# A graph network's second node stage in units of four tiles, with the third layer's neighbour product in it

## The chip, the cores and the metric

The kernel runs on one core of one Trainium2 chip. The metric is the device time of one execution in microseconds; the median of three runs is given.

## The reference, cut to what matters

Four graph layers follow one another over 6250 nodes of 256 features and 100000 edges. Each adds its result to its input and normalises the rows. The second and the third are:

```python
# second layer: x, edges src -> tgt
agg = segment_sum(proj[src] * attn[:, :, None], tgt)        # attention sums
h_local = layer_norm(elu(agg + x + gat_b), ln_local_g, ln_local_b)
h_attn = layer_norm(x + y[inv], ln_global_g, ln_global_b)   # y: a scan over the sorted nodes
gate = sigmoid(h_local @ wl.T + h_attn @ wg.T)
h = gate * h_local + (1.0 - gate) * h_attn
ff = relu(h @ ff1_w.T + ff1_b) @ ff2_w.T + ff2_b
x = layernorm(x + layer_norm(h + ff, ln2_g, ln2_b))
# third layer: mean of the neighbours beside the node itself
h_neigh = segment_sum(x[src], dst) / maximum(counts, 1.0)[:, None]
x = layernorm(x + concatenate((x, h_neigh), axis=1) @ W_left + b_left + x @ W_right)
```

`W_left` is 512 x 256; its lower half multiplies `h_neigh`. All is float32.

## The kernel before, in words

The nodes lie in T = 49 tiles of 128 (P) rows of D = 256 columns; KD = 2 blocks of 128 columns make a row. `xr` (the layer's input and residual) and `acc` (the sums of an edge pass, later the rows of the next table) stay in SBUF for all tiles. A layer is an edge pass (`edge_pass`), which gathers rows of a table in DRAM by an edge's source and adds them up in `acc`, then `denominators`, then a node stage, which works on all tiles and writes the next table. `program` (L2077) calls them in turn; each stage is a `Stage` with its own buffers and semaphores, and ends with all engines done. In a stage each engine runs its own list of instructions, in the order in which its function (`sync`, `gpsimd`, `scalar`, `tensor`, `vector`) issues them; what crosses engines waits on semaphores. `Chain` links instructions of one engine that depend on one another.

**The second layer's node stage**, `layer1_nodes` (L1628), takes G = 7 tiles at a time, NG = 7 groups, in a loop on each engine (`Fori`): what `begin` issues for the next group stands inside `end` of the group before. `Group` (L898) holds what groups share: `stats` (L917, L920: mean and variance of each row, on VectorE), `root` (L929, ScalarE's `Sqrt`), `scale` (L936 to L945, the normalisation on VectorE, then gain and shift over the whole group), `transposes` (L951), `evacuate` (L956), `product` (L962). A group gathers its rows of `y_seq` by GpSimd (L1680) with indices that ScalarE copies first (L1686). VectorE makes the sums' quotient, residual, bias and elu (from L1773 on; ScalarE's `Exp` is L1695) and two norms; TensorE turns both results and multiplies them by `wl` and `wg`; ScalarE's `Sigmoid` (L1704) is the gate. VectorE blends (from L1790), TensorE turns `h` (after L1799) and makes the feed-forward: `ff1` in four slabs of 128 columns (L1758), ScalarE's `Relu` (`feed`, L1691), `ff2` (L962); VectorE adds it (L1804), the bias (L1806), normalises with gain and shift, adds the residual and normalises again into `xr`. SP stores each group of `xr` to `tab2` (L1671).

**The third layer's node stage**, `layer2_nodes` (L1881), goes by `SUBS`, pairs of tiles with one single at a group's end, PER = 4 a group and 28 in all. A `Product` (L1022) turns a pair's rows (`turn`, L1038), moves them (`move`, L1048), multiplies (`make`, L1060) and, for the next table, evacuates (`take`, L1066). There are two of them: `sage` multiplies `acc` by the lower half of `W_left`, and VectorE adds that, divided by the counts, to `xr` (L1936); the other multiplies the normalised `xr` by the next layer's weights, 264 columns, and its rows go to `acc` and `tab3`. `split_rows` (L1084) then copies `es`. The upper half of `W_left` and `W_right` are worked off beside the edge pass between the two stages (`SageBeside`, L1825) and lie in `xr` by then.

The first layer's node stage (`layer0_nodes`, L1089) adds (L1149), normalises, projects and stores in the same way, without a first product; the last one (`layer3_end`, L2017) adds the quotient by tile (L2060) and normalises on ScalarE (L2040). The second layer's scan (`mamba`) has `Exp`, `Ln` and `Exp` one after another on ScalarE (L1409 to L1413), recorded at its helper's line L1362.

Of the kernel before, what the change touches and what calls it, by code (L numbers as in the profile page):

```python
# [6 lines left out]
I32 = mybir.dt.int32  # L7
# [31 lines left out]
G = 7  # L39
# [1588 lines left out]
def layer1_nodes(nc, c, acc, xr, rden, rank_i, y_seq, w, table):  # L1628
# [4 lines left out]
    with Stage(nc, "node1") as st:  # L1633
        grp = Group(nc, c, st)
# [4 lines left out]
        names = ("gat_b", "ln_local_g", "ln_local_b", "ln_global_g", "ln_global_b", "ff2_b", "ln2_g", "ln2_b")  # L1639
        v = {n: st.sb(n, [P, D]) for n in names}  # L1640
        ridx = st.sb("ridx", [P, G], I32)
        a, hl, yg, gate, h = (st.sb(x, [P, G, D]) for x in ("a", "hl", "yg", "gate", "h"))
        lT, gT, rT = st.sb("lT", [P, KD, G, P]), st.sb("gT", [P, KD, G, P]), st.sb("rT", [P, MF, G, P])
        (weights, staged, go, y_got, chain, neg, pos_, var, rooted, hl_set, hg_set, turned, moved, gated, gate_set, h_set,
         f_made, f_set, ff_made, ff_taken, out_set, kept) = (st.sem(x) for x in (
             "weights", "staged", "go", "y_got", "chain", "neg", "pos", "var", "rooted", "hl_set", "hg_set", "turned",
             "moved", "gated", "gate_set", "h_set", "f_made", "f_set", "ff_made", "ff_taken", "out_set", "kept"))

        def hidden(m):

            return grp.pT[:, :, :, :].rearrange("p (u g) k n -> p u (g k) n", u=2)[:, m % 2, 0:G, :]

        def pipeline(engine, begin, end):

            begin(0)
            with engine.Fori(0, NG - 1) as it:
                end(it, lambda: begin(it + 1))
            end(NG - 1, None)

        with nc.Block() as block:  # L1660
            @block.sync
            def _(sp):
                for dst, src in ((wl[:, :, :], halves_of(w["wlT"])), (wg[:, :, :], halves_of(w["wgT"])),
                                 (f1[:, :, :], halves_of(w["ff1_wT"])), (f2[:, :, :], w["ff2_wT"].rearrange("(k p) n -> p k n", p=P))):
                    sp.dma_start(dst, src).then_inc(weights, 16)
                sp.dma_start(f1b[:, :], w["ff1_b"].rearrange("(k p) -> p k", p=P), allow_slow_non_contiguous=True).then_inc(weights, 16)
                for n in names:
                    sp.dma_start(v[n][:, :], row_bc(w[n])).then_inc(weights, 16)
                with sp.Fori(0, NG) as it:
                    wait_alone(sp, st.passed, out_set, it * G + G)  # L1670
                    sp.dma_start(tiles_of(table)[:, bass.ts(it, G), :], xr[:, bass.ts(it, G), :]).then_inc(kept, 16)  # L1671
                sp.wait_ge(kept, 16 * NG)

            @block.gpsimd
            def _(pool):
                with pool.Fori(0, NG) as it:
                    pool.wait_ge(staged, it + 1)
                    pool.sem_inc(go, 1)
                    for i in range(G):
                        pool.indirect_dma_start(out=yg[:, i, :], out_offset=None, in_=y_seq,  # L1680
                                                in_offset=bass.IndirectOffsetOnAxis(ap=ridx[:, i:i + 1], axis=0)).then_inc(y_got, 16)

            @block.scalar
            def _(act):
                def stage_index(i):
                    act.activation(ridx[:, :], rank_i[:, bass.ts(i, G)], ACT.Copy).then_inc(staged, 1)  # L1686
# [10 lines left out]
                def begin(i, between=None):  # L1697
# [3 lines left out]
                    if between:  # L1701
                        between()
# [473 lines left out]
```

## Time and profile before

| | us |
|---|---|
| median of 3 runs (lowest, highest) | 8769.81 (8768.77, 8776.59) |
| profiled execution | 8779.48 |
| its span | 8777.8 |
| second layer's node stage, from 4665.6 to 5235.5 of the span | 569.9 |
| third layer's node stage, from 6295.7 to 6493.2 | 197.5 |

The page gives each engine's busy time over the whole span, `busy us (share of the span) xinstructions`:

```profile
PE 5217.7 (59%) x16913; PEld 3418.7 (39%) x16914; DVE 5857.5 (67%) x11845; ACT 3431.2 (39%) x10745; POOL 5893.3 (67%) x5946
```

PE is TensorE, PEld its weight loads, DVE VectorE, ACT ScalarE, POOL GpSimd. These shares are means over stages of different kinds; the edge passes fill most of the span. The rows further down are of single stages.

### The profile page before, as it was taken

What the parts mean: (1) busy time and instruction counts of PE and PEld (TensorE: products, weight loads), DVE (VectorE), ACT (ScalarE), POOL (GpSimd) and SP (SyncE); (2) the same over time, 40 slices, a digit from 0 to 9 for tenths busy, and PEclk for the clock granted to TensorE, in tenths of its full rate; (3) what the DMA queues carried; (4) which work ended last, traced back from release to release, by engine and by line L of the source; (5) the groups of instructions that cost most, each with busy time, mean ns of one, the idle gap of its engine ahead of it and who ended that gap; (6) DMA issues with size and microseconds to landing.
All of it is one profiled execution on the core that took longest, in us unless ns stands there. A gap on an engine that the chain in (4) does not pass through costs nothing. (4 is left out here: it accounts for less than half of the span.)

```text
span 8777.8 us, 111367 instructions
## 1 busy us (share of the span) xinstructions
PE 5217.7 (59%) x16913; PEld 3418.7 (39%) x16914; DVE 5857.5 (67%) x11845; ACT 3431.2 (39%) x10745; POOL 5893.3 (67%) x5946
## 2 busy tenths in 40 slices
PE   0033155656576776577775656666667777677775
PEld 0021044445232333344443444444445444445443
DVE  9989644445699999766666864444446666655556
ACT  0001033333444444588883210000048888533333
POOL 4777777776788888577772117777427777377775
PEclk9999977777777777777777878778877777777777
DMA  1021133333100000344551003333225555354444
GB/s 31 1 20 39 50 105 105 105 105 111 41 10 10 14 10 8 92 133 132 132 132 51 25 29 105 105 105 105 75 80 133 133 133 133 93 134 131 130 130 118
DMA packets 383968, 731.14 MB, mean 83 GB/s; under 512 B 137089, under 2 KB 205074, under 8 KB 383186
## 3 DMA queue, kind: packets, MB, share of 16 engines
q0 software_dynamic: 254432, 564.71, 24.1%
q1 hardware_dynamic: 129394, 164.96, 6.7%
q14 instruction: 106, 0.87, 0.0%
q8 instruction: 36, 0.59, 0.0%
HBM read 672.47 MB, written 56.81 MB: 83 GB/s over the span
## 5 line engine op out<-in xcount | busy, mean ns | idle before, releaser
L730 POOL DMA_INDIRECT pass_g<-tab,pass_stage x3328 | 3167.6, 952 | 1190.8 <-issue 1009.7
L751 PE MATMUL pass_agg<-pass_msg,pass_oh 128*128 128x260 f32 (+2 forms) x6656 | 2519.5, 545 | 725.9 <-ACT pass_msg L692 521.6
L813 DVE TENSOR_TENSOR acc<-acc,pass_agg 128x260 f32 (+2 forms) x4160 | 1762.8, 424 | 1528.5 <-PE pass_agg L751 1090.4
L751 PEld LDWEIGHTS pass_agg<-pass_msg,pass_oh 128*128 128x128 f32 x6656 | 1711.0, 273 | 1409.4 <-ACT pass_msg L692 483.7
L692 ACT ACTIVATE pass_msg<-pass_g,pass_msg 128x64 f32<-128x64 f32 (+1 forms) x7488 | 1954.0, 351 | 10.1
L161 POOL DMA_INDIRECT by_dst<-mamba_spay,mamba_sidx x782 | 1022.3, 1307 | 255.4 <-issue 228.0
L730 POOL DMA_INDIRECT pass_g<-table,pass_stage x832 | 786.6, 945 | 269.2 <-issue 253.1
L199 POOL DMA_INDIRECT by_src<-place_spay,place_sidx x782 | 750.5, 960 | 309.8 <-issue 237.8
L751 PE MATMUL pass_agg<-pass_g,pass_oh 128*128 128x258 f32 x1664 | 562.2, 510 | 402.0 <-DMA pass_g<-tab,pass_stage 381.8
L739 PE MATMUL pass_ed<-pass_edb,pass_ohT 128*128 x2520 | 340.8, 185 | 772.7 <-issue 679.0
L1274 PE MATMUL mamba_pY<-mamba_hC,ident 128*128 128x448 f32 x896 | 535.2, 733 | 352.4 <-DVE mamba_hC L1564 352.3
L751 PEld LDWEIGHTS pass_agg<-pass_g,pass_oh 128*128 128x128 f32 x1664 | 425.5, 263 | 534.5 <-issue 439.1
L739 PEld LDWEIGHTS pass_ed<-pass_edb,pass_ohT 128*128 128x128 bf16 x2520 | 247.8, 98 | 989.6 <-issue 924.2
L692 ACT ACTIVATE pass_msg<-pass_g,e_src_weight 128x256 f32<-128x256 f32 x832 | 343.2, 494 | 667.7 <-DMA pass_g<-table,pass_stage 667.7
L787 DVE TENSOR_TENSOR pass_oh<-pass_iota,e_local 128x1024 f32<-128x1024 f32 x424 | 516.5, 1219 | 8.2 <-issue 0.5
L1555 DVE TENSOR_TENSOR_SCAN mamba_h<-mamba_dA,mamba_last_h,mamba_dB 128x448 f32<-128x448 f32 x448 | 490.9, 1139 | 11.0 <-issue 11.0
L792 DVE TENSOR_SCALAR pass_ohT<-pass_row,pass_number 128x1024 bf16<-128x1024 bf16 x318 | 162.6, 511 | 501.8 <-issue 498.3
L671 ACT ACTIVATE pass_stage<-e_index 128x8 int32 (+1 forms) x416 | 85.4, 208 | 1023.2 <-PE pass_agg L751 968.0
L685 ACT ACTIVATE pass_msg<-pass_ee 128x32 f32<-128x32 f32 (+1 forms) x312 | 70.2, 225 | 1028.1 <-DVE pass_ee L808 904.4
L1274 PEld LDWEIGHTS mamba_pY<-mamba_hC,ident 128*128 128x128 f32 x896 | 197.2, 239 | 592.6 <-DVE mamba_hC L1564 463.7
L1422 ACT ACTIVATE mamba_dA<-mamba_dt,mamba_a_neg 128x448 f32<-128x448 f32 x448 | 273.0, 661 | 332.3 <-DVE mamba_dt L1526 194.9
L1680 POOL DMA_INDIRECT node_yg<-y_seq,node_ridx x49 | 66.5, 1357 | 386.5 <-ACT node_ridx L1686 373.7
(322 smaller groups left out, 6283.5 us busy)
## 6 DMA issues: line engine op xcount, KB each, us to landing
pass_row<-local_rows SPq DMA_DIRECT2D x318, 256.0 KB, 3.6
pass_g<-tab,pass_stage POOLq DMA_INDIRECT x3328
pass_g<-table,pass_stage POOLq DMA_INDIRECT x832
tab<-acc SPq DMA_DIRECT2D x14, 910.0 KB, 4.3
by_src<-place_spay,place_sidx POOLq DMA_INDIRECT x782
by_dst<-mamba_spay,mamba_sidx POOLq DMA_INDIRECT x782
tab<-acc SPq DMA_DIRECT2D x7, 899.5 KB
place_x_in<-in_x_dram SPq DMA_DIRECT2D x7, 896.0 KB, 5.2
```

Source lines behind the costliest of these rows:

```text
L161: pool.indirect_dma_start(out=self.listed, out_offset=bass.IndirectOffsetOnAxis(ap=self.sidx[:, k, j:j + 1], axis=0), in_=self.spay[:, k, ...
L199: pool.indirect_dma_start(out=self.listed, out_offset=bass.IndirectOffsetOnAxis(ap=self.sidx[:, k, j:j + 1], axis=0), in_=self.spay[:, k, ...
L692: last = act.activation(msg[:, k % 2, j, h * hw:(h + 1) * hw], g[:, k, j, h * hw:(h + 1) * hw], ACT.Copy, scale=by)
L730: pool.indirect_dma_start(out=g[:, k, j, 0:gw], out_offset=None, in_=table, in_offset=bass.IndirectOffsetOnAxis(ap=stage[:, k, j:j + 1], a ...
L739: last = pe.matmul(p_ed[k % 2][:, j, 0:6 * heads], ohT[:, k % DEEP, j * P:(j + 1) * P], edb[:, tid[j], :, :], start=True, stop=True)
L751: pe.matmul(p_agg[j % 4][:, 0:mw], oh[:, k, j, :], msg[:, k % MD, j, 0:mw], start=True, stop=True).then_inc(agg, 1)
L787: dve.tensor_tensor(oh[:, k % DEEP, :, :], bc(p_iota[:, 0:P], 1, B), bc(e.local[:, bass.ts(batch, B)], 2, P), ALU.is_equal).then_inc(oh_se ...
L792: dve.tensor_scalar(ohT[:, k % DEEP, :], row[:, k % 2, :], number[:, 0:1], None, ALU.is_equal).then_inc(turned_set, 1)
L813: dve.tensor_tensor(acc[:, tid, 0:mw], acc[:, tid, 0:mw], p_agg[j % 4][:, 0:mw], ALU.add).then_inc(added, 1)
L1274: pe.matmul(pY[k][:, 0:TS], ident[:, :], hC[:, n % 2, k, :], start=n == 0, stop=n == NSTATE - 1).then_inc(y_made, 1)
L1422: act.activation(dA[:, n % 2, k, :], dt[:, par, k, :], ACT.Exp, scale=a_neg[:, k, n:n + 1]).then_inc(dA_set, 1)
L1555: dve.tensor_tensor_scan(h[:, k, :], dA[:, n % 2, k, :], dB[:, k, :], last_h[:, k, n:n + 1], ALU.mult, ALU.add).then_inc(state.sem, 1)
```

## The change

`layer1_nodes` is written anew. The tiles go in 13 units, one tile and then twelve times four (`UNITS`), in loops written out. Five units are in work at once, one step each: in turn `i` TensorE turns and gates unit `i`, makes the feed-forward of `i - 1`, and the product of `i - 4`; VectorE takes the sums of `i - 2`, begins `i + 1`, finishes `i - 2` and blends `i`; ScalarE and GpSimd follow in the order shown. A class `Norm` does the norms: VectorE the statistics and the inverse of the variance, ScalarE the root, GpSimd the offset (mean times root, negated), ScalarE the scaling, an `Identity` with scale and bias, by tile. The gains and shifts of the first two norms are applied where ScalarE moves the turned rows out of PSUM (`move`). The gate is made turned, by `Tanh` of half the sum; the blend is made turned too, and `h` is added to the feed-forward's sums by a product with the identity (`sums`). The gather takes its indices straight from `rank_i`, into two buffers.

New in the stage is the third layer's product: the finished rows of a unit are turned, moved (`move_out`), multiplied by the lower half of `W_left` (`low`), and evacuated to `acc` (`take_out`), from which SP stores them to `tab2`. So the edge pass gathers and sums rows that are multiplied already, and `layer2_nodes` drops `sage`: VectorE takes `acc` itself. Its one `Product` gets two buffers for turned rows.

The diff, cut to its core:

```diff
+UT = 4
+UNITS = [(0, T % UT)] * (T % UT > 0) + [(lo, UT) for lo in range(T % UT, T, UT)]
+NU = len(UNITS)
...
+class Norm:
...
+    def inverse(self, link, u, n):
...
+        link(dve.tensor_scalar(self.inv[:, :, 0:n], self.mv[:, :, 0:n, 1], EPS, None, ALU.add))
+        link(dve.reciprocal(self.inv[:, :, 0:n], self.inv[:, :, 0:n]))
+        dve.tensor_scalar(self.less_mean[:, :, 0:n], self.mv[:, :, 0:n, 0], -1.0, None, ALU.mult).then_inc(self.seen, 1)
...
+    def root(self, act, u, n):
...
+        act.activation(self.rstd[:, :, 0:n], self.inv[:, :, 0:n], ACT.Sqrt).then_inc(self.rooted, 1)
...
+    def offset(self, pool, u, n):
...
+        pool.tensor_tensor(self.less[:, :, 0:n], self.less_mean[:, :, 0:n], self.rstd[:, :, 0:n], ALU.mult).then_inc(self.offset_set, 1)
...
+    def scale(self, act, u, i_set, to, rows, n):
...
+        for i in range(n):
+            last = act.activation(to[:, i, :], rows[:, i, :], ACT.Identity, scale=self.rstd[:, i_set, i:i + 1], bias=self.less[:, i_set, i:i + 1])
+        return last
...
+                for u, (lo, n) in enumerate(UNITS):
+                    sp.wait_ge(x_taken, u + 1)
+                    sp.dma_start(tiles_of(table)[:, lo:lo + n, :], acc[:, lo:lo + n, 0:D]).then_inc(kept, 16)
...
+                def gather(u):
...
+                    for i in range(n):
+                        pool.indirect_dma_start(out=yg[:, u % 2, i, :], out_offset=None, in_=y_seq,
+                                                in_offset=bass.IndirectOffsetOnAxis(ap=rank_i[:, lo + i:lo + i + 1], axis=0)).then_inc(y_got[u % 2], 16)
...
+                for i in range(NU + 3):
+                    ahead, two, three, later = units(i, -1, 2, 3, -2)
+                    if three is not None:
+                        third.offset(pool, three, size(three))
+                    if two is not None:
+                        second.offset(pool, two, size(two))
+                    if ahead is not None:
+                        first.offset(pool, ahead, size(ahead))
+                    if later is not None:
+                        gather(later)
...
+                def exponential(u):
...
+                    act.activation(x, a[:, u % 2, 0:size(u), :], ACT.Relu, scale=-1.0).then_inc(neg_set, 1)
...
+                    act.activation(x, x, ACT.Exp, scale=-1.0).then_inc(e_set, 1)
...
+                def move(u, j, to, gain, shift):
...
+                        last = act.activation(to[:, k, 0:size(u), :], p_turn[:, k, 0:size(u), :], ACT.Identity,
+                                              scale=gain[:, k:k + 1], bias=shift[:, k:k + 1])
...
+                def gates(u):
...
+                    act.activation(gate[:, :, 0:size(u), :], p_gate[:, :, 0:size(u), :], ACT.Tanh, scale=0.5).then_inc(gate_set, 1)
...
+                def scale_second(u):
...
+                    second.scale(act, u, 0, x, x, size(u)).then_inc(second.scaled, 1)
...
+                def scale_third(u):
...
+                    third.scale(act, u, 0, xr[:, lo:lo + n, :], s[:, u % 2, :, :], n).then_inc(third.scaled, 1)
...
+                def move_out(u):
...
+                    act.activation(xT[:, :, 0:size(u), :], p_turn[:, :, 0:size(u), :], ACT.Copy).then_inc(x_moved, 1)
...
+                def take_out(u):
...
+                    for i in range(0, n, 2):
+                        k = min(2, n - i)
+                        last = act.activation(acc[:, lo + i:lo + i + k, 0:D], out_rows(i // 2, k), ACT.Copy)
+                    last.then_inc(x_taken, 1)
...
+                    ahead, now, one, two, three, four = units(i, -1, 0, 1, 2, 3, 4)
+                    if now is not None:
+                        move(now, 0, lT, cols["ln_local_g"], cols["ln_local_b"])
+                    if one is not None:
+                        feed(one, 0)
+                        feed(one, 1)
+                    if now is not None:
+                        move(now, 1, gT, cols["ln_global_g"], cols["ln_global_b"])
+                    if ahead is not None:
+                        exponential(ahead)
+                    if one is not None:
+                        feed(one, 2)
+                    if three is not None:
+                        third.root(act, three, size(three))
+                    if two is not None:
+                        second.root(act, two, size(two))
+                    if one is not None:
+                        feed(one, 3)
+                    if three is not None:
+                        scale_third(three)
+                    if two is not None:
+                        scale_second(two)
+                    if four is not None:
+                        move_out(four)
+                    if ahead is not None:
+                        first.root(act, ahead, size(ahead))
+                        scale_first(ahead)
+                    if now is not None:
+                        gates(now)
+                    if four is not None:
+                        take_out(four)
...
+                def gates(u):
...
+                                last = pe.matmul(p_gate[:, m, 0:n, :], weight[:, k, m * P:(m + 1) * P], x[:, k, 0:n, :],
+                                                 start=j + k == 0, stop=j + k == KD)
...
+                def turn_out(u):
...
+                    pe.wait_ge(third.scaled, u + 1)
...
+                    for i in range(n):
+                        for k in range(KD):
+                            last = pe.transpose(p_turn[:, k, i, :], xr[:, lo + i, k * P:(k + 1) * P], c.ident[:, :])
...
+                def project(u):
...
+                    pe.wait_ge(x_moved, u + 1)
...
+                    for i in range(n):
+                        for k in range(KD):
+                            last = pe.matmul(out_rows(i // 2, 2)[:, i % 2, :], xT[:, k, i, :], low[:, k, :], start=k == 0, stop=k == KD - 1)
+                    last.then_inc(x_made, 1)
...
+                def sums(u):
...
+                    for i in range(size(u)):
+                        for m in range(MF):
+                            pe.wait_ge(f_set, u * MF + m + 1)
+                            pe.matmul(p_s[:, i, :], rT[:, m, i, :], f2[:, m, :], start=m == 0, stop=False)
+                        for k in range(KD):
+                            last = pe.matmul(p_s[:, i, k * P:(k + 1) * P], hT[:, u % 2, k, i, :], c.ident[:, :], start=False, stop=k == KD - 1)
+                    last.then_inc(s_made, 1)
...
+                for i in range(NU + 4):
+                    now, one, four = units(i, 0, 1, 4)
...
+                    if four is not None:
+                        turn_out(four)
+                    if now is not None:
+                        gates(now)
+                    if four is not None:
+                        project(four)
+                    if one is not None:
+                        sums(one)
...
+                def local(u):
...
+                    link(dve.tensor_tensor(x.rearrange("p g (h c) -> p g h c", h=HEADS),
+                                           acc[:, lo:lo + n, 0:D].rearrange("p g (h c) -> p g h c", h=HEADS),
+                                           bc(rden[:, lo:lo + n, :], 3, HC), ALU.mult))
+                    link(dve.tensor_tensor(x, x, xr[:, lo:lo + n, :], ALU.add))
+                    dve.tensor_tensor(x, x, bc(wide["gat_b"][:, :], 1, n), ALU.add).then_inc(a_set, 1)
...
+                def elu(u):
...
+                    dve.wait_ge(e_set, u + 1)
+                    link(dve.scalar_tensor_tensor(x, e[:, 0:n, :], -1.0, x, ALU.add, ALU.max))
+                    first.stats(link, 0, x, n)
+                    first.inverse(link, u, n)
...
+                def blend(u):
...
+                    dve.wait_ge(gate_set, u + 1)
+                    link(dve.tensor_tensor(l, l, g, ALU.subtract))
+                    link(dve.scalar_tensor_tensor(x, x, 1.0, l, ALU.add, ALU.mult))
...
+                    dve.scalar_tensor_tensor(h, x, 0.5, g, ALU.mult, ALU.add).then_inc(h_set, 1)
...
+                def take(u):
...
+                    dve.wait_ge(s_made, u + 1)
...
+                    dve.tensor_tensor(x, p_s[:, 0:n, :], bc(wide["ff2_b"][:, :], 1, n), ALU.add).then_inc(s_taken, 1)
...
+                def finish(u):
...
+                    dve.wait_ge(second.scaled, u + 1)
+                    link(dve.tensor_tensor(x, x, bc(wide["ln2_g"][:, :], 1, n), ALU.mult))
+                    link(dve.tensor_tensor(x, x, bc(wide["ln2_b"][:, :], 1, n), ALU.add))
+                    link(dve.tensor_tensor(x, x, xr[:, lo:lo + n, :], ALU.add))
+                    third.stats(link, 0, x, n)
+                    third.inverse(link, u, n)
...
+                for i in range(NU + 2):
+                    ahead, now, two = units(i, -1, 0, 2)
+                    if two is not None:
+                        take(two)
+                    if ahead is not None:
+                        local(ahead)
+                        far(ahead)
+                        elu(ahead)
+                    if two is not None:
+                        finish(two)
+                    if now is not None:
+                        blend(now)
...
-def layer2_nodes(nc, c, acc, xr, rcnt, w_left, w1, wa, table, es, edtab):
+def layer2_nodes(nc, c, acc, xr, rcnt, w1, wa, table, es, edtab):
...
                 for q in range(NQ):
-                    if q + PER < NQ:
-                        sage.move(act, q + PER)
-                    if q % PER == 0:
-                        grp.root(act, q // PER + 1, var, rooted)
-                    proj.move(act, q)
-                    proj.take(act, q, acc)
+                    g = SUBS[q][0]
+                    if q % PER == 1 and g + 1 < NG:
+                        grp.root(act, g + 2, var, rooted)
+                    if q % PER == PER - 1:
+                        proj.take(act, q, acc)
+                    if q + 1 < NQ:
+                        proj.move(act, q + 1)
+                    if q % PER != PER - 1:
+                        proj.take(act, q, acc)
...
+                def turn(q):
                     if q % PER == 0:
                         pe.wait_ge(y_set, q // PER + 1)
                     proj.turn(pe, q, xr)
-                    if q + PER < NQ:
...
+                for q in range(NQ):
+                    if q % PER != PER - 1:
+                        turn(q + 1)
                     proj.make(pe, q, wide)
+                    if q % PER == PER - 1 and q + 1 < NQ:
+                        turn(q + 1)
...
-                    for q in range(g * PER, (g + 1) * PER):
-                        _, lo, n = SUBS[q]
-                        dve.wait_ge(sage.made, q + 1)
-                        for i in range(n):
-                            last = dve.scalar_tensor_tensor(xr[:, lo + i, :], sage.out[q % 2][:, i, :], rcnt[:, lo + i, :], xr[:, lo + i, :],
-                                                            ALU.mult, ALU.add)
...
-                        last.then_inc(sage.taken, 1)
+                    for t in range(g * G, (g + 1) * G):
+                        dve.scalar_tensor_tensor(xr[:, t, :], acc[:, t, 0:D], rcnt[:, t, :], xr[:, t, :], ALU.mult, ALU.add).then_inc(chain, 1)
+                        link.n += 1
...
-        layer1_nodes(nc, c, acc, xr, rden, rank_i, y_seq, l1, tab2)
+        layer1_nodes(nc, c, acc, xr, rden, rank_i, y_seq, l1, halves_of(a["L2_gnn_W_left"])[:, KD:2 * KD, :], tab2)
...
-        layer2_nodes(nc, c, acc, xr, rden4, a["L2_gnn_W_left"], a["L3_gnn_W1"], wa3, tab3, es, edtab)
+        layer2_nodes(nc, c, acc, xr, rden4, a["L3_gnn_W1"], wa3, tab3, es, edtab)
```

## Rows read from the trace of the kernel before

**Rows 1.** Busy time by windows, two stages: window, length, engines, granted clock, DMA, GB/s

```profile
4665.60:5235.50 569.90, 341.69 (x1302) 254.80 (x1302) 410.16 (x751) 128.57 (x124) 66.52 (x49) 0.77 0.09 27
6295.70:6493.20 197.50, 134.65 (x588) 108.48 (x588) 61.18 (x208) 44.01 (x92) 0.00 (x0) 0.85 0.11 36
```

**Rows 2.** Groups by line, VectorE, second layer's stage: busy, mean ns | idle before

```profile
L917 DVE BATCH_NORM_STATS2 node_s<-node_h 128x6 f32<-128x256 f32 x98 | 33.4, 412 | 0.5
...
L920 DVE BATCH_NORM_AGGREGATE node_mv<-node_s 128x2 f32<-128x6 f32 x196 | 16.1, 154 | 1.0
...
L1806 DVE TENSOR_TENSOR node_h<-node_h,node_ff_b 128x1792 f32<-128x1792 f32 x7 | 14.2, 2026 | 1.0 <-DVE node_h L1804 0.5
```

**Rows 3.** Waits, second layer's stage: who waited for whom, total, times, longest

```profile
DVE node_rstd L936 <- ACT node_dev L929: 43.0, 28, 4.0
DVE node_h L1804 <- PE node_pO L962: 33.9, 1, 33.9
```

**Rows 4.** Third layer's stage: its longest wait, and VectorE's timeline at either end

```profile
DVE xr L1936 <- PE node_s_out L1060: 110.7, 28, 9.0
...
6297.07 0.17 DVE L1928 COPY node_wide<-wa 128x16 f32<-128x16 f32 x1 [1.40 <-PEq L77]
...
6487.53 0.36 DVE L1084 COPY es<-acc 128x196 f32<-128x196 f32 x1 [14.96 <-ACT acc L1066]
```

**Rows 5.** Timeline (start, us, count, idle before), VectorE, first and last node stages

```profile
2143.21 2.02 DVE L1149 TENSOR_TENSOR xr<-xr,acc 128x1792 f32<-128x1792 f32 x1
...
2213.22 0.36 DVE L1084 COPY es<-acc 128x196 f32<-128x196 f32 x1 [10.30 <-ACT acc L1066]
...
8724.46 2.86 DVE L2060 SCALAR_TENSOR_TENSOR xr<-acc,rden,xr 128x256 f32<-128x256 f32 x7
```

**Rows 6.** The page's costliest groups: a VectorE instruction of 1024 columns in the passes

```profile
L787 DVE TENSOR_TENSOR pass_oh<-pass_iota,e_local 128x1024 f32<-128x1024 f32 x424 | 516.5, 1219 | 8.2 <-issue 0.5
```

**Rows 7.** Timeline, TensorE and its weight loads (products of 512), second layer's stage

```profile
5135.67 1.69 PE L951 MATMUL node_pT<-ident,node_hl 128*128 128x128 f32 x14
...
5173.89 3.25 PE L951 MATMUL node_pT<-ident,node_h 128*128 128x128 f32 x14 [12.17 <-DVEq L1799]
...
5195.29 12.35 PE L962 MATMUL node_pO<-node_f,node_rT 128*128 128x256 f32 x56 [1.10 <-ACT node_rT L1691]
...
5185.44 0.19 PEld L1758 LDWEIGHTS node_pT<-node_lT,node_f 128*128 128x128 f32 x1 [0.24 <-issue]
5185.87 0.19 PEld L1758 LDWEIGHTS node_pT<-node_lT,node_f 128*128 128x128 f32 x1 [0.24 <-issue]
```

**Rows 8.** ScalarE: a group by line, then timelines of stages and scan

```profile
L1048 ACT ACTIVATE node_p_xT<-node_p_turn 128x512 f32<-128x512 f32 x21 | 12.6, 600 | 27.7 <-PE node_p_turn L1038 27.7
...
8733.57 2.07 ACT L2040 ACTIVATE xr<-xr,node_bias,node_rstd 128x256 f32<-128x256 f32 x4 [1.54 <-DVE node_bias L2054]
...
4896.01 1.69 ACT L1695 ACTIVATE node_hl<-node_hl 128x1792 f32<-128x1792 f32 x1
...
4906.45 0.30 ACT L929 ACTIVATE node_dev<-node_mv,node_eps 128x7 f32<-128x7 f32 x1
...
2273.47 1.28 ACT L1362 ACT_TABLE_LOAD   x1
2274.76 1.04 ACT L1362 ACTIVATE mamba_e<-mamba_dtx,mamba_two 128x896 f32<-128x896 f32 x1
2275.82 1.28 ACT L1362 ACT_TABLE_LOAD   x1
```

**Rows 9.** Timeline, VectorE in the scan, and GpSimd's casts by line: min/median/max ns

```profile
2234.99 2.28 DVE L1578 COPY mamba_sel<-identb 32x4096 bf16<-32x4096 bf16 x1
...
L157 POOL CAST mamba_sidx<-e_weight x34: 209/216/2192, 2235.1 to 3515.2; 128x23 int32 x32, 128x23 int32<-128x23 f32 x2
```

**Rows 10.** Timeline, VectorE, the second layer's stage at its first and last instruction

```profile
4680.98 2.02 DVE L1773 TENSOR_TENSOR node_a<-acc,rden 128x1792 f32<-128x1792 f32 x1 [14.34 <-DMA node_ln_b<-in_L_gnn_ln_b_dram]
...
5235.50 0.29 DVE L835 COPY pass_iota<-iota 128x128 f32<-128x128 f32 x1 [5.33 <-PEq L77]
```

More of the change, by code:

```diff
@@ L1633, in layer1_nodes @@
+def layer1_nodes(nc, c, acc, xr, rden, rank_i, y_seq, w, w_next, table):
     with Stage(nc, "node1") as st:
-        grp = Group(nc, c, st)
         FF = 2 * D
@@ L1649, in hidden @@
[L1649 to L1658, printed above, removed]
+        cols = {n: st.sb(n, [P, KD]) for n in ("ln_local_g", "ln_local_b", "ln_global_g", "ln_global_b")}
+        wide = {n: st.sb(n, [P, D]) for n in ("gat_b", "ff2_b", "ln2_g", "ln2_b")}
@@ L1660, in layer1_nodes, with units, out_rows @@
+        first, second, third = Norm(st, "first", 2), Norm(st, "second", 1), Norm(st, "third", 1)
+        loads = 6 + len(cols) + len(wide)
+        size = lambda u: UNITS[u][1]
+        def units(i, *lags):
+            return [i - lag if 0 <= i - lag < NU else None for lag in lags]
+        def out_rows(bank, n):
+            return p_f[bank][:, :, :].rearrange("p t n -> p (t n)")[:, 0:n * D].rearrange("p (t d) -> p t d", d=D)
         with nc.Block() as block:
@@ L1765, in _, with turn @@
-                pe.wait_ge(weights, 16 * 13 + 1)
-                pipeline(pe, begin, end)
+                def turn(u, j, src, ready):
+                    pe.wait_ge(ready, u + 1)
+                    if u + j >= 1:
+                        pe.wait_ge(moved, 2 * u + j)
+                    if u >= 5 and j == 0:
+                        pe.wait_ge(x_moved, u - 4)
+                    for i in range(size(u)):
+                        for k in range(KD):
+                            last = pe.transpose(p_turn[:, k, i, :], src[:, u % 2, i, k * P:(k + 1) * P], c.ident[:, :])
+                    last.then_inc(turned, 1)
@@ new lines, in _ @@
+                pe.wait_ge(weights, 16 * loads)
+                for i in range(NU + 4):
+                    now, one, four = units(i, 0, 1, 4)
+                    if now is not None:
+                        turn(now, 0, a, local_set)
+                    if one is not None:
+                        hidden(one, 0)
+                        hidden(one, 1)
+                    if now is not None:
+                        turn(now, 1, yg, first.scaled)
+                    if one is not None:
+                        hidden(one, 2)
+                        hidden(one, 3)
+                    if four is not None:
+                        turn_out(four)
+                    if now is not None:
+                        gates(now)
+                    if four is not None:
+                        project(four)
+                    if one is not None:
+                        sums(one)
@@ new lines, in _ @@
+                dve.wait_ge(weights, 16 * loads)
+                local(0)
+                far(0)
+                elu(0)
+                for i in range(NU + 2):
[8 more added lines that the diff above has]
+                        finish(two)
+                    if now is not None:
+                        blend(now)
```

303 lines of the change are left out of this document (146 added, 157 removed).

## The prediction

> **What bounds the kernel now.** The view of busy time by windows comes first, over the two stages that the diff edits: the second layer's node stage lasts 569.9 us, VectorE busy for 410 of them and TensorE for 342, at a mean granted clock of 0.77; the third layer's lasts 197.5 us, TensorE busy for 135 and VectorE for 61 [rows 1]. The first is to be read as VectorE's stage. By groups of lines, a whole-group `tensor_tensor` takes 2.03 us, and there are 17 in a group of seven tiles, beside four times statistics and normalisation [rows 2]. Its idle time there is small waits on ScalarE, and one of 33.9 us at the end, where the last group's feed-forward has nothing beside it [rows 3]. The second is TensorE's stage: in the waits, VectorE stood 110.7 us for the product of sums and lower left weight [rows 4], and the projection shares TensorE with it. No other stage changes: the pass between them gathers rows of the same width, and multiplying rows before the sum or the sum after is linear. So the sum needs only two stages.
>
> **Third layer's node stage.** The 49 tiles' transposes, products and evacuations for the lower left weight go; VectorE scales and adds straight from `acc`. What stays is the first layer's node stage line for line: add, statistics, normalise, project, store. That stage takes 70.0 us from its first add at 2143.21 to the copy of `es` at 2213.22 [rows 5]. Its add is one instruction of 2.02 us per group, here it is seven that take 2.86 together in the last stage, which has the same line [rows 5]: 7 x 0.84 = 5.9 us more, 76 in all. From 6297.1 that puts the copy of `es` at 6373, for 6487.5 now [rows 4]: **114 us saved**. Bounds: 105 if TensorE runs half of the projection at its low clock, 117 if the seven adds cost no more than one.
>
> **Second layer's node stage, work of a unit of four tiles.** VectorE: 12 instructions of 1024 columns at 1.22 [rows 6], 1.25 with their gap, 15.0; four times statistics, four tiles of the 0.34 and 0.08 that one takes in rows, 7.0; three `inverse` of three small instructions, 2.1; **24.1**. I price `scalar_tensor_tensor` like `tensor_tensor`. Per tile this is 6.0, against 8.4 now (410 / 49). TensorE: a product of 256 columns stands as two records, 56 in 12.35 us, 0.44 each; one of 512 columns as two of 0.43; a transpose 0.12 at TensorE's high level of 2.4 GHz, after busy time, and 0.23 at the low one of 1.2, after 12 us of idle time [rows 7]. A unit has 24 transposes (2.9), 16 products of 512 columns (13.8), 24 of 256, eight of them new (10.6), and 8 against the identity (1.9): **29.2**, twice that at half clock. ScalarE: 16 scalings at 0.5 (four took 2.07), four moves and four `feed` of 0.65 to 0.7, four instructions of 1024 columns (`Relu`, `Exp`, `Tanh`, `move_out`; 1.05, between the 0.60 for 512 and the 1.69 for 1792), two of 512 in `take_out`, three roots of 0.3, and table loads of 1.28 [rows 8]: about **23.6** with three loads. Gains, shifts and bias of the norms thus leave VectorE for ScalarE, where they ride in instructions that were needed anyway. GpSimd keeps its 49 gathers, now up to two units ahead, and gets three small offsets a unit; seven index copies on ScalarE go. SP issues 13 stores for seven; all but the last lie beside later turns.
>
> **Loads of a table.** No row shows `Tanh`. Between `Exp`, `Ln` and `Exp` of one stage every change of function is a load of 1.28 us [rows 8], so I take three per unit (`Exp`, `Sqrt`, `Tanh`). The bounds are two and three. The Trainium skill, ScalarE: Activation LUTs, Table sets, says `tanh` lies in the set of `exp`, and also that `Ln` then `Exp` need one load; rows 8 deny the second. By it a unit would have two loads, and the sum would be 15 us lower.
>
> **A turn in steady state.** Each engine has its order written out, so I follow the queues from D, where VectorE's `take` finds the sums made. `take` ends at D+3.7, `local` at D+7.45; then ScalarE runs without a break: `Relu`, load, `Exp` to 10.95, `feed` 11.6, load 12.9, two roots 13.4, `feed` 14.0, eight scalings 18.0, `move_out` 19.1. GpSimd's offset stands between root and scaling. It takes 0.2 us alone, but 2.19 beside a VectorE copy [rows 9]; bounds 0 and 2, I take 0.5, since a `feed` covers part: `move_out` ends at 19.6. VectorE, done with `elu` at 15, waits for the second norm's scalings until 18.5, in `finish`. TensorE has waited about 3 us in `project` for `move_out`, with `sums` queued behind it and VectorE's next `take` behind that: 24 products and 8 more are 12.5, D+32.1, and I add 1 for a start at the low clock after the wait. **The turn is 33 us.** VectorE's own round (scalings and `Tanh` to 26.9, `blend` to 30.7) and TensorE's 29.2 are shorter, but close. Its bounds are 29.2, if TensorE never waits, and 39, if all three offsets are held 2 us.
>
> **The sum.** Loads of weights 15.4, as now (4665.6 to 4681.0 [rows 1, 10]; one transfer more). The first three turns lack take, finish or project and are chains of `local`, `Exp`, norm, gates: 25, 22 and 28, together 75. Turns 3 and 4, without the new product, 28 and 30. Seven full turns, 231. Two turns without `local`, TensorE's own time, 28.5 and 23.5. The tail of the last unit: take 3.7, both norms' scaling 9.7, finish 6.3, transposes and product at the low clock 6.9, moves 2.3, the store and barrier 5.3 as now [rows 10], 34. In all 465, against 569.9: **105 us saved**. With 114 it is 219. The profiled execution took 8779.5 and lies 0.1% above the median of 8769.8; taken from the median, **8551 us**. Written-out loops need more instructions fetched; the third layer's stage is written out today and stands for the price, nothing.
>
> **Rivals.**
> *Two loads a unit:* `Tanh` finds the table that `Exp` left, and twelve turns are 1.28 us shorter: 8536. Against it, rows 8 reload at each change of function; for it, no row. The Trainium skill, ScalarE: Activation LUTs, Table sets, is what names it.
> *A wait behind each load*, as long as the load itself: three times 1.28 in twelve turns, 8597. Against it, the instruction behind a load starts 0.01 us after the load's end [rows 8]. The Trainium skill, ScalarE: Activation LUTs, What ACT_TABLE_LOAD costs, speaks against this change: it counts 1.38 us of drain beside each load, so about 50 us in all. The trace does not agree.
> *The chain is longer:* GpSimd's offsets wait for VectorE's `finish`, and TensorE, having waited in `project`, runs `project` and `sums` at the low clock. For it: 2.19 for 0.2 [rows 9], 3.25 for 1.69 after 12 us of idle time [rows 7]. Against it: the wait is about 3 us, not 12. A turn of 42 is nine turns of 9 more: 8632.
> *TensorE stays at the low clock*, the other side: with about 90% of the turn in TensorE's work, its clock decides. At 1.2 GHz throughout, the 29.2 are 58, a turn 60, and eleven turns cost 297 us more: 8848, slower. It decides from a turn of 53, a mean clock of 0.58. For it: the stage begins and restarts at half clock. Against it: the same stage has 0.77 with longer waits [rows 1], and long rows run at the high one [rows 7].
> That the change doesn't do what it says can't be for the third layer: its product is gone. That the new one isn't hidden is in the sum already.
>
> **How the numbers follow.** Forecast 0.48, two loads 0.25, a wait behind each 0.03, longer chain 0.20, low clock 0.04. The forecast's own range is 8524 (turn 29.2) to 8593 (turn 39). The range adds two loads at the short turn below, and most of the longer chain above: 8497 to 8625. Faster by over 0.2%, some 18 us and about what a measurement of this kernel can tell from no change: 0.95; within it 0.01, where a longer chain meets a slow start; slower 0.04.
>
> **What would show it.** The second layer's stage near 465 us, full turns of 33 from one `take` to the next; TensorE waiting in `project` on ScalarE's `move_out`, and granted 0.85 or more; two or three loads a unit; the third layer's stage near 83 us with VectorE's adds following one another. It is wrong if turns differ by more than 6 us, if the passes change, or if the third layer's stage is not under 95.

## The result and the profile after

The changed kernel takes **8537.18 us** (median of 4 runs, 8534.71 to 8544.6), the kernel before 8773.2 (4 runs, 8768.77 to 8777.3): a ratio of 0.9731, 95% interval 0.9716 to 0.9747. The forecast was 8551, its range 8497 to 8625. The time that came is the one worked out for the rival with two table loads, 8536; the two stages did not come out by that rival's sum, though, as the rows show.

The profiled execution took 8534.71, its span is 8533.0. Busy time by windows, after: the two stages, then the stretch to the first `take`, a full turn, and the tail from the last `take` (window, length, PE, PEld, DVE, ACT, POOL, granted clock, DMA share, GB/s). A granted clock of 1.00 is TensorE's high level, 2.4 GHz, throughout, and 0.50 would be the low one, 1.2:

```profile
4661.75:5101.08 439.33, 368.62 (x1494) 250.98 (x1494) 286.44 (x665) 270.92 (x445) 64.15 (x88) 0.92 0.11 35
6161.11:6240.38 79.27, 59.15 (x294) 48.44 (x294) 59.31 (x208) 30.19 (x64) 0.00 (x0) 0.91 0.26 86
...
4661.75:4722.44 60.69, 22.88 (x88) 16.95 (x88) 28.71 (x66) 29.39 (x47) 13.86 (x16) 0.64 0.22 67
...
4891.15:4920.78 29.63, 28.77 (x122) 19.43 (x121) 23.14 (x53) 21.38 (x35) 5.33 (x7) 1.00 0.11 36
...
5065.39:5101.08 35.69, 17.68 (x72) 14.13 (x70) 9.50 (x26) 12.29 (x23) 0.40 (x2) 0.78 0.13 45
```

Beside [rows 1]: the second layer's stage fell from 569.9 to 439.3, the third layer's from 197.5 to 79.3, 130.6 and 118.2 less, 248.8 in all. The spans differ by 244.8. The stage begins 3.9 earlier, where nothing was changed; 5.4 are lost in the short stage behind the third layer's, as the next rows but two show; of the other 2.5, 2.3 lie behind the start of the last pass, where nothing was changed (1119.3 before, 1121.6 here, 1120.1 when the changed kernel was run again). In a full turn TensorE is busy 28.8 of 29.6 us at a clock of 1.00. The stage was VectorE's; it is now nearly TensorE's.

The timeline of one full turn (start, us, engine, line, count, idle before):

```profile
4920.78 1.23 DVE L1989 TENSOR_TENSOR node_s<-node_p_s,node_ff_b 128x1024 f32<-128x1024 f32 x1 [1.90 <-PE node_p_s L1919]
...
4928.16 1.06 ACT L1765 ACTIVATE node_e<-node_a 128x1024 f32<-128x1024 f32 x1 [0.75 <-DVE node_a L1957]
4929.24 1.06 ACT L1767 ACTIVATE node_e<-node_e 128x1024 f32<-128x1024 f32 x1
...
4930.90 1.28 ACT L1664 ACT_TABLE_LOAD   x1
...
4932.40 0.67 ACT L1792 ACTIVATE node_rT<-node_p_f,node_f1b 128x512 f32<-128x512 f32 x1
4932.97 2.06 ACT L1675 ACTIVATE xr<-node_s,node_third_less,node_third_rstd 128x256 f32<-128x256 f32 x4
...
4936.90 1.00 ACT L1806 ACTIVATE node_xT<-node_p_turn 128x1024 f32<-128x1024 f32 x1
...
4942.40 1.28 ACT L1786 ACT_TABLE_LOAD   x1
4943.70 1.02 ACT L1786 ACTIVATE node_gate<-node_p_gate 128x1024 f32<-128x1024 f32 x1
...
4932.48 0.20 POOL L1670 TENSOR_TENSOR node_third_less<-node_third_less_mean,node_third_rstd 128x4 f32<-128x4 f32 x1 [17.98 <-ACT node_third_rstd L1664]
...
4937.95 3.72 PE L1908 MATMUL node_p_f<-node_low,node_xT 128*128 128x256 f32 x16 [0.85 <-ACT node_xT L1806]
```

The reader can follow the forecast's chain: `take` at 4920.78, `Relu` 7.4 later, `Exp` at once and **without a load**, one load ahead of the roots, `move_out` done at 4937.90, then TensorE's products, for which it had waited 0.85. The next `take` is at 4950.40. There are two loads a turn, before the roots and before `Tanh`; `Exp` finds `Tanh`'s table. The Trainium skill, ScalarE: Activation LUTs, Table sets, puts `exp` and `tanh` in one set. Here the trace agrees: of the 29 loads in the whole stage one is `Exp`'s, in the fill, behind a root. `Tanh` starts 0.02 us after its load's end, so no wait stands behind a load.

VectorE's timeline of the third layer's stage, first add and copy of `es`, beside [rows 4]:

```profile
6162.17 2.85 DVE L2131 SCALAR_TENSOR_TENSOR xr<-acc,rden,xr 128x256 f32<-128x256 f32 x7
...
6235.07 0.36 DVE L1084 COPY es<-acc 128x196 f32<-128x196 f32 x1 [9.52 <-ACT acc L1066]
```

That is 72.9 us. And VectorE's timeline of the stage behind it (`bounds`), first before (with the same line of the first layer's bound stage ahead of it), then after:

```profile
2233.18 0.36 DVE L987 TENSOR_TENSOR bound_z<-edtab,bound_top 128x196 f32<-128x196 f32 x1 [5.77 <-POOL bound_top L997]
...
6494.21 0.36 DVE L987 TENSOR_TENSOR bound_z<-edtab,bound_top 128x196 f32<-128x196 f32 x1 [0.52 <-POOL bound_top L997]
```

```profile
6240.38 0.50 DVE L985 TENSOR_REDUCE bound_m<-es 128x4 f32<-128x196 f32 x1 [4.65 <-PEq L77]
6246.76 0.36 DVE L987 TENSOR_TENSOR bound_z<-edtab,bound_top 128x196 f32<-128x196 f32 x1 [5.88 <-POOL bound_top L997]
```

The all-reduce over partitions on GpSimd, not touched by the change, came 5.4 us later. The forecast did not look there, though the trace of before has the same price once: 5.77 us in the first layer's bound stage.

### The profile page after: what moved, and what is told of

Read it like the earlier page. It is cut to its first block and busy times, and to the rows that moved or that the text cites. A ratio compares the mean times of both kernels' runs of the same rounds, so it can differ in the third digit from the quotient of the medians.

```text
span 8533.0 us, 111300 instructions
## 1 busy us (share of the span) xinstructions
PE 5149.7 (60%) x16811; PEld 3338.8 (39%) x16812; DVE 5729.5 (67%) x11760; ACT 3559.6 (42%) x11038; POOL 5879.7 (69%) x5985
## 5 line engine op out<-in xcount | busy, mean ns | idle before, releaser
L161 POOL DMA_INDIRECT by_dst<-mamba_spay,mamba_sidx x782 | 1004.8, 1285 | 255.4 <-issue 228.0
```

The costliest lines, as they stand in the source:

```text
L161: pool.indirect_dma_start(out=self.listed, out_offset=bass.IndirectOffsetOnAxis(ap=self.sidx[:, k, j:j + 1], axis=0), in_=self.spay[:, k, ...
```

## The experiments

All start from the changed kernel. The interval of a ratio is some 0.0015 to either side, 13 us, so edits of a few microseconds are read from the profile: full turns repeat to a few hundredths, and the whole stage, where an edit left it alone, to about a microsecond (439.3, 438.9 and 438.0). The first four ran on one chip, where before took 8789.55 and the ratio 0.9731 stands for 8553; the next three on another, with before at 8777.06; the last two on a third. The three with zeros had one run each.

**The gate by Sigmoid.**

```diff
-act.activation(gate[:, :, 0:size(u), :], p_gate[:, :, 0:size(u), :], ACT.Tanh, scale=0.5).then_inc(gate_set, 1)
+act.activation(gate[:, :, 0:size(u), :], p_gate[:, :, 0:size(u), :], ACT.Sigmoid).then_inc(gate_set, 1)
...
-link(dve.scalar_tensor_tensor(x, x, 1.0, l, ALU.add, ALU.mult))
+link(dve.tensor_tensor(x, x, l, ALU.mult))
...
-dve.scalar_tensor_tensor(h, x, 0.5, g, ALU.mult, ALU.add).then_inc(h_set, 1)
+dve.tensor_tensor(h, x, g, ALU.add).then_inc(h_set, 1)
```

> The gate by Sigmoid instead of Tanh of half the sum, VectorE's three instructions after it kept at three. Chain theory: a turn of 29.62 us is the chain from the take to the sums, and the load that Exp was spared stands in it; Sigmoid lies in another table than Exp, so a unit has three loads, the full turn becomes 29.62 + 1.28 = 30.9, TensorE's wait for move_out grows from 0.85 to 2.1, its clock stays at 1.00, and eleven turns cost 14 us: 8551, the time that the prediction forecast for three loads. TensorE theory: its own 28.8 us set the turn and the load is hidden, no more than 0.4 us a turn, 8541. The prediction's own price for three loads was a turn of 33: that would be 8574.

Measured: 8564.15 us, ratio 0.9745 (0.9729 to 0.9761), some 11 us more; by the trace the stage takes 455.1, 15.7 more. ScalarE's group of `Exp`'s loads by line, then TensorE's timeline at `project`:

```profile
L1767 ACT ACT_TABLE_LOAD x12 | 15.4, 1283 | 0.2
```

```profile
4824.84 5.25 PE L1908 MATMUL node_p_f<-node_low,node_xT 128*128 128x256 f32 x16 [2.56 <-ACT node_xT L1806]
...
4857.27 5.41 PE L1908 MATMUL node_p_f<-node_low,node_xT 128*128 128x256 f32 x16 [2.13 <-ACT node_xT L1806]
...
4889.86 3.72 PE L1908 MATMUL node_p_f<-node_low,node_xT 128*128 128x256 f32 x16 [2.13 <-ACT node_xT L1806]
```

The third load is back before every `Exp`, and the turn is 30.90, as the chain has it. So a turn with three loads is 30.9, not the 33 of the prediction. In the first two full turns the products after the wait took 5.25 and 5.41 instead of 3.72 us, a start at the low clock (the mean clock of either turn is 0.95). In the five later ones, after a wait of 2.13 like that of the second, they did not.

**The all-reduce paid early.** At the end of GpSimd's list in the node stage:

```diff
+pool.wait_ge(third.offset_set, NU)
+pool.partition_all_reduce(spare[:, :], third.less[:, 0, 0:1], P, bass.bass_isa.ReduceOp.max).then_inc(reduced, 1)
+pool.wait_ge(reduced, 1)
```

> GpSimd ends the second layer's node stage with one all-reduce over partitions of a small tile that nothing reads. Theory: GpSimd pays for the change from an ordinary instruction (the offsets) to the all-reduce of the bound stage, and that is the 5.88 us that VectorE waits there, for 0.52 before; paid at the end of the node stage it lies beside the tail: the wait falls to 0.5, and the time by 5.4 us, to 8532. Rival: the wait comes from fetching the instruction after a long stretch of gathers, or from the shorter third stage; then it stays at 5.9 and the time at 8537.

Measured: 8546.78 us, ratio 0.9724 (0.9708 to 0.974), by itself not to be told from the change's 0.9731; the profile decides. GpSimd's timeline at the end of the node stage, and VectorE's in the bound stage:

```profile
5085.56 0.20 POOL L1670 TENSOR_TENSOR node_third_less<-node_third_less_mean,node_third_rstd 128x4 f32<-128x4 f32 x1 [11.85 <-ACT node_third_rstd L1664]
5091.68 0.38 POOL L1759 PARTITION_ALL_REDUCE node_spare<-node_third_less  x1 [5.92 <-issue]
```

```profile
6249.46 0.36 DVE L987 TENSOR_TENSOR bound_z<-edtab,bound_top 128x196 f32<-128x196 f32 x1 [0.52 <-POOL bound_top L997]
```

The 5.9 us now stand between the last offset and the spare all-reduce, where nothing waits for GpSimd; the bound stage's wait is back at 0.52. What brings the price is in the records of GpSimd's sequencer (POOLq), which come in pairs (line, count, duration in ns, first and last start): before the change, after it, and in this run.

```profile
L997 POOLq MODIFY_POOL_CONFIG  x2: 11/14/16, 2227.1 to 2227.2; - x2
```

```profile
L1670 POOLq MODIFY_POOL_CONFIG  x2: 43/43/43, 4669.4 to 4669.4; - x2
L997 POOLq MODIFY_POOL_CONFIG  x4: 11/11/16, 2226.5 to 6240.6; - x4
```

```profile
L1759 POOLq MODIFY_POOL_CONFIG  x2: 11/11/11, 5085.9 to 5086.0; - x2
L997 POOLq MODIFY_POOL_CONFIG  x2: 12/14/17, 2231.3 to 2231.3; - x2
```

Before, one pair stands at an all-reduce, the first layer's, which is the one that cost 5.77. After, there is a pair at the first offset (L1670), where GpSimd had to wait for ScalarE anyway, and one more at the bound stage's all-reduce; in this run that one has gone to the spare all-reduce. So the price falls due at the first all-reduce behind the offsets, the first `tensor_tensor` that this kernel gives to GpSimd. Gathers stand between the spare all-reduce and the next in this run, and 68 casts, 34 copies and a fill stood between the first two all-reduces of the kernel before; neither brought a new pair. The Trainium skill, GPSIMD Engine Reference, Instruction dispatch, says that the first call of a newly loaded GpSimd routine costs about 6 us; the trace agrees with 5.4 and 5.9.

**`move_out` ahead of the second norm's scaling.** In ScalarE's order:

```diff
+if four is not None:
+    move_out(four)
 if two is not None:
     scale_second(two)
-if four is not None:
-    move_out(four)
```

> ScalarE moves the turned rows out before it scales the second norm, not after. Chain theory: the chain from the take to the product loses two microseconds, TensorE's wait of 0.85 us for move_out goes, and the turn becomes TensorE's own 28.8; nine turns save 7 us of the stage, 439 to 432, the time 8530. Rival: VectorE, which gets the second norm's rows 1.0 us later, ends its blend later and TensorE then waits for that, so the turn stays at 29.6 and the time at 8537.

Measured: 8544.38 us, ratio 0.9719 (0.9703 to 0.9735); the stage 429.3, 10.1 less. A full turn, by windows:

```profile
4868.71:4897.26 28.55, 28.55 (x123) 19.54 (x122) 23.07 (x55) 21.39 (x35) 6.24 (x7) 1.00 0.12 37
```

TensorE is busy for the whole turn. The 0.85 was the chain's, and behind it stands TensorE's own work. In the same turn the timeline shows GpSimd's offsets beside VectorE, the third norm's and the first norm's:

```profile
4880.18 1.41 DVE L1645 BATCH_NORM_STATS2 node_first_s<-node_a 128x6 f32<-128x256 f32 x4
4880.41 0.20 POOL L1670 TENSOR_TENSOR node_third_less<-node_third_less_mean,node_third_rstd 128x4 f32<-128x4 f32 x1 [15.99 <-ACT node_third_rstd L1664]
...
4885.87 1.23 DVE L1998 TENSOR_TENSOR node_s<-node_s,node_ln_g 128x1024 f32<-128x1024 f32 x1 [3.22 <-ACT node_s L1675]
4886.01 1.14 POOL L1670 TENSOR_TENSOR node_first_less<-node_first_less_mean,node_first_rstd 128x8 f32<-128x8 f32 x1 [5.25 <-ACT node_first_rstd L1664]
```

Beside VectorE's statistics an offset takes 0.20 us; beside VectorE's `tensor_tensor` in `finish` it ends only when that one does, after 1.14. In the changed kernel that offset comes late beside the same instruction and took 0.24 in the full turn above. It is not in the chain to the product.

**Without the third layer's product.** `turn_out`, `move_out`, `project` and `take_out` go (its weight is still loaded), SP stores the finished rows of `xr`, and the third layer's stage is the one of before:

```diff
-    sp.wait_ge(x_taken, u + 1)
-    sp.dma_start(tiles_of(table)[:, lo:lo + n, :], acc[:, lo:lo + n, 0:D])
+    sp.wait_ge(third.scaled, u + 1)
+    sp.dma_start(tiles_of(table)[:, lo:lo + n, :], xr[:, lo:lo + n, :])
```

> The second layer's stage in units as after the change, but without the third layer's product: finished rows are stored as they are, and the third layer's stage is the one of before, with its own product. Chain theory: without move_out the turn is VectorE's round, about 26.9 us; nine turns save 2.7 each and the tail some 10, the stage is about 404 instead of 439, the third layer's stage 197 again: 8537 - 35 + 118 = 8620. So the product costs 35 us where it now stands. Rival, the product was hidden: the stage stays at 430 or more, 8650. Rival, TensorE sets the turn: 24.3 us, the stage at 380, 8596.

Measured: 8628.1 us (2 runs), ratio 0.9816 (0.9796 to 0.9836), 75 us more than the change. The stage takes 397.0, the third layer's 194.2; a full turn by windows, and TensorE's longest wait of a full turn in its timeline, at two of the turns:

```profile
4837.55:4865.19 27.64, 24.44 (x96) 15.68 (x96) 23.08 (x55) 19.50 (x32) 6.24 (x7) 1.00 0.13 39
```

```profile
4865.32 1.12 PE L1878 MATMUL node_p_f<-node_hT,node_f 128*128 128x512 f32 x2 [3.19 <-DVE node_hT L1969]
...
4948.22 5.40 PE L1878 MATMUL node_p_f<-node_hT,node_f 128*128 128x512 f32 x8 [3.19 <-DVE node_hT L1969]
```

So the two parts can be told apart: the units alone save 173 us of the second layer's stage, and the product costs 42 of them where it now stands, for 115 that it cost in a stage of its own. Without it the turn is VectorE's round, 27.6 us with waits of 2.3 and 1.5 for ScalarE in it, and TensorE waits up to 3.2 us a turn for `blend`. Behind this wait, too, TensorE's clock fell in some turns only: the eight products took 5.13 to 5.40 in three of seven full turns (mean clock 0.94) and 3.70 in the others.

**Both gains together,** beside the changed kernel, unedited, on the same chip.

> The changed kernel itself, unedited, beside the next two on one chip: a ratio of 0.973 to before, a second-layer stage of 439 us, a turn of 29.6.

> Both edits that gained alone: the all-reduce at the end of GpSimd's node stage, and move_out ahead of the second norm's scaling. They lie in different stages, so theory: the gains add, 5.5 us and 10 us, a ratio to before some 0.0018 below that of the changed kernel on the same chip, the stage at 429 and the bound stage's wait at 0.5. Rival: the earlier edge pass meets something else and one of the gains is given back; then less than 10 us in all.

Measured: the changed kernel 8538.23 us (8529.93 to 8539.16, 5 runs), ratio 0.9729 (0.9716 to 0.9742), stage 438.0, turn 29.62; both edits **8522.22** (8519.04 to 8528.94, 5 runs), ratio 0.9711 (0.9698 to 0.9724), stage 430.4, wait 0.52. The runs of the two do not overlap, and this is the fastest of all. By the medians the gains add to 16 us; by the rows they are 7.6 in the stage and 5.5 in the bound stage, 13, and the rest is within what runs of one kernel differ by.

**A longer chain.** Zeros written to a spare tile by GpSimd, six times ahead of the second norm's offset, then twelve and twenty-four times ahead of the third's:

```diff
+pool.wait_ge(third.rooted, three + 1)
+for i in range(12):
+    if 12 * three + i >= 3:
+        pool.wait_ge(dallied, 12 * three + i - 2)
+    pool.memset(spare[:, i % 3, :], 0.0).then_inc(dallied, 1)
 third.offset(pool, three, size(three))
```

> GpSimd writes zeros into a spare tile six times, 560 columns each, between the root and the second norm's offset in every turn: some 5 to 6 us in the chain from the take to move_out. Chain theory: the turn grows by what is put in, 29.6 to about 35, TensorE waiting some 6 us in project. The question is the clock then. If it falls after such a wait, the products of project and sums run at the low level for a while, the turn is 37 to 39 and the mean clock under 0.95 in every full turn; that is the prediction's rival of the longer chain, which had 42. If the clock stays at 1.00, the turn is 35 and the rival overpriced the wait.

> The zeros before the third norm's offset, twelve times 0.52 us as they took in the run before, 6.2 us; there about 0.3 us of slack is left, where the second norm's offset had 2.1. Chain theory: the turn grows by 5.9 to 35.5, TensorE waiting 6.7 us in project. Clock: if such a wait costs the high level, project's sixteen products take 5 us or more instead of 3.7 and the turn is 37 or more in every full turn; if not, 35.5 at a clock of 1.00.

> Twice that, 12.4 us: a wait of TensorE of 12.9 us, as long as the one after which the transposes of before ran at the low level, and a turn of 41.7 by the chain alone, the 42 of the prediction's rival. Clock theory: now project and the first sums run at the low level, 4 us more, 45 to 46, a mean clock near 0.85. Rival, the clock stays: 41.7.

Measured: 8552.85, 8623.05 and 8706.56 us. GpSimd's timeline of the first, then a full turn of each by windows:

```profile
4881.99 3.09 POOL L1757 MEMSET node_spare<- 128x560 f32 x6
...
4870.16:4900.76 30.60, 28.77 (x122) 19.43 (x121) 24.60 (x53) 21.49 (x35) 8.36 (x13) 1.00 0.11 35
```

```profile
4927.86:4965.39 37.53, 30.80 (x122) 20.90 (x121) 23.52 (x53) 21.48 (x35) 11.47 (x19) 0.91 0.09 29
...
4950.91 5.75 PE L1914 MATMUL node_p_f<-node_low,node_xT 128*128 128x256 f32 x16 [6.72 <-ACT node_xT L1812]
```

```profile
5008.38:5052.69 44.31, 31.50 (x122) 21.40 (x121) 23.52 (x54) 21.48 (x35) 17.55 (x31) 0.85 0.08 24
...
5037.51 6.45 PE L1914 MATMUL node_p_f<-node_low,node_xT 128*128 128x256 f32 x16 [12.81 <-ACT node_xT L1812]
5043.80 1.89 PE L1923 MATMUL node_p_s<-node_f,node_rT 128*128 128x256 f32 x8
```

The first missed its expectation: six writes took 3.1 us, not 5 to 6, and 2.1 of them lay beside the third norm's scaling, so the turn grew by 1.0 alone, at a clock of 1.00. In the second, the chain's 35.5 and a start at the low clock in **every** full turn give 37.5: `project` takes 5.75 instead of 3.72. In the third, 41.7 becomes 44.3, less than the 45 to 46 expected: `project` takes 6.45, but the first eight records of `sums` behind it take 1.89, as they do in the changed kernel. A microsecond in the chain is a microsecond of the turn, and the waits of 6.7 and 12.8 us cost TensorE 2.0 and 2.7 on top. Shorter waits did so in some turns only: behind 1.9 to 3.2 us, in the Sigmoid run and without the product, the products took 1.4 to 1.7 longer in five full turns and no longer in nine.

## Why the prediction was right, and where a term was off

- **The two stages as the whole of it:** right but for the bound stage's 5.4 us; with that and the earlier start the stages account for the span's 244.8 to 2.5, and the pass between them takes 1060 us as before (5101.1 to 6161.1, [rows 1] 5235.5 to 6295.7).
- **Third layer's stage:** the first layer's stage line for line, forecast 76 us from first add to `es`, measured 72.9: 70.0 there and 2.9 here, less than 7 x 0.84 = 5.9, above all since VectorE waits 1.9 less for the root in the first two groups and 0.8 less for the last rows (9.52 for 10.30 [rows 5]). Saved 118.2 for 114.
- **Second layer's stage:** forecast 465, measured 439.3. By its terms: loads 15.1 for 15.4; the first three turns 71.7 for 75; turns 3 and 4 26.2 and 27.6 for 28 and 30; the seven full turns 207.4 for 231; the two without `local` 28.5 and 27.2 for 28.5 and 23.5 (in the second TensorE waits 5.2 for `move_out` and runs `project` in 5.60); the tail 35.7 for 34. Of the 26 us, 23.6 lie in the full turns.
- **The full turn is the term that was mis-sized,** 29.62 for 33. The chain was the right one, and TensorE did wait in `project` for `move_out`. Four prices in it were not: the third load, taken by likeness to `Exp`, `Ln`, `Exp` [rows 8], did not come (1.28, and the Sigmoid run shows that it would have cost just that); the start at the low clock after the wait did not come (1.0; the wait was 0.85, not 3); GpSimd's offset of 0.20 lay beside a `feed` (0.5); and the rest, 0.6, is above all ScalarE's instructions, which start 0.1 before the one ahead ends where they don't depend on it.
- **Work of the engines in a turn:** TensorE 28.8 for 29.2, VectorE 23.1 for 24.1, ScalarE 21.4 for 23.6 with a load more. The lower bound of the turn, 29.2 if TensorE never waits, was the measured turn within half a microsecond, and with `move_out` moved it is 28.55.
- **The range.** Its lower end, 8497, does not come out of its terms: 8524 less the 15 us of the loads is 8509. The measured time lies above both.
- **The rivals.** Two loads a unit: that is what happened, yet its 1.28 a turn is less than half of the turn's miss of 3.4. That its sum, 8536, is met within 2 us is chance: the turn gave more, and the bound stage and the gap between spans and medians took that back. A wait behind each load: excluded, 0.02 us. The longer chain: the offsets of the second and third norm, the ones in the chain, ran beside VectorE's statistics and took 0.20, so its first half fell away; it is not wrong in kind, since an offset beside `finish` did wait for VectorE (1.14, of the first norm, with `move_out` moved). The writes on GpSimd show what such a chain costs, 37.5 for one of 35.5 and 44.3 for one of 41.7, with `project` at the low clock but not `sums`, which the rival had there too. TensorE at the low clock throughout: 1.00 in full turns, 0.64 in the fill.
- **What was not seen at all:** the 5.4 us of the all-reduce two stages on, and that the profiled execution of after would be the fastest of its four; that of before lies above its median, as the prediction allowed for. So 244.8 by spans is 236 by medians.

## What to carry to other kernels

When a stage is rewritten as a pipeline with written orders, follow the one chain that closes on itself and set each engine's own work beside it. Where the two lie close, as here with 29.6 and 28.8 us, the order of two instructions on a third engine (here `move_out`) decides which of them sets the turn, and in this case the engine's own work, 29.2, was the better forecast than the chain's 33. A product that had a stage of its own cost its whole chain there, 115 us; put into a pipeline with slack it cost 42, little more than a third. And look for the next user of each engine to which a new kind of instruction is given, even stages later.

## What the runs showed that was not expected

- An all-reduce over partitions on GpSimd came 5.4 us later once 39 small `tensor_tensor` had run on GpSimd since the last one, with a pair of `MODIFY_POOL_CONFIG` ahead of it; gathers between two all-reduces cost nothing (0.52 us of wait before the change), and casts, copies and a fill brought no such pair. A spare all-reduce in an idle stretch took the price off the path.
- A small `tensor_tensor` on GpSimd took 0.20 us beside VectorE's statistics and up to 1.14 beside VectorE's `tensor_tensor` of 1024 columns.
- `Exp` after `Tanh` needs no load; after `Sigmoid` or `Sqrt` it takes one of 1.28 us.
- The same wait of TensorE, 2.13 us, was followed by products at the low clock in one turn (5.41 us) and at the high clock in the next (3.72). Without the product 3.19 us did the same (5.40 and 3.70). What decides between the two was not tried further and stays open.
